# Edits in an eight-core transformer block: the second attention's entry reordered, two Relus on ScalarE for odd expert pairs, the first gate freed from the other weights

**Trace summary.** One profiled execution on the slowest core, in us unless ns is written; L12 is line 12 of the kernel. 1 busy time (PEld: TensorE's weight loads), 2 busy tenths in 40 slices (PEclk: granted clock), 3 DMA queues, 4 the chain that ended last, 5 costly groups with the idle time before them and its releaser, 6 DMA issues. The chain is left out here.

```text
span 1060.0 us, 17263 instructions; the slowest of 8 cores (1056.6 to 1060.0 us)
## 1 busy us (share of the span) xinstructions
PE 946.6 (89%) x5806; PEld 410.8 (39%) x5806; DVE 740.6 (70%) x1317; ACT 681.3 (64%) x1181; POOL 669.1 (63%) x746
## 2 busy tenths in 40 slices
PE   5879899899999998999999998898978679999947
PEld 2434333333433334333333353343433225556522
DVE  5697577777877777777776454666348848888656
ACT  4856476666666676766666764456545349999924
POOL 4978566667666676676567664554544338888834
PEclk9999999999999999999999999999989859999968
DMA  8500100010000001000000000000000000000000
GB/s 236 146 1 1 31 1 1 2 30 1 1 17 15 2 1 30 2 1 1 1 1 1 1 1 1 1 1 1 1 1 1 0 1 2 2 2 2 1 1 11
DMA packets 20008, 14.59 MB, mean 14 GB/s; under 512 B 5040, under 2 KB 17232, under 8 KB 19920
## 3 DMA queue, kind: packets, MB, share of 16 engines
q1 hardware_dynamic: 19920, 13.48, 4.8%
HBM read 10.06 MB, written 0.26 MB: 10 GB/s over the span
## 5 line engine op out<-in xcount | busy, mean ns | idle before, releaser
L775 POOL TENSOR_TENSOR HL<-H,HH 128x512 f16<-128x512 f32 x192 | 226.7, 1183 | 235.6 <-ACT HH L733 235.6
L1645 DVE TENSOR_REDUCE MX<-PS 128x2 f32<-128x1024 f32 x128 | 155.8, 1217 | 13.6 <-PE PS L1627 13.2
L721 ACT ACTIVATE SG<-PS 128x512 f32<-128x512 f32 x150 | 89.7, 598 | 104.2 <-PE PS L351 102.8
L1638 ACT ACTIVATE P<-PS 128x1024 f32<-128x1024 f32 x128 | 132.1, 1032 | 25.5 <-PE PS L1621 25.0
L1458 POOL TENSOR_TENSOR PL<-P,PH 128x512 f16<-128x512 f32 x109 | 125.3, 1173 | 31.7 <-ACT PH L1436 29.8
L848 DVE SCALAR_TENSOR_TENSOR H<-SG,PS 128x512 f32<-128x512 f32 x106 | 72.4, 683 | 100.6 <-PE PS L351 74.4
L733 ACT CAST HH<-H 128x512 f16<-128x512 f32 x192 | 117.8, 614 | 15.2 <-DVE H L848 15.0
L718 ACT ACTIVATE SG<-PS 128x512 f32<-128x512 f32 x106 | 63.0, 595 | 82.5 <-PE PS L351 82.1
L349 PE MATMUL PS<-XTH,WG 128*128 128x512 f16 x256 | 98.0, 383 | 9.5 <-issue 3.9
L349 PE MATMUL PS<-XTH,WU 128*128 128x512 f16 x256 | 98.0, 383 | 4.4 <-DVE H L848 4.3
L349 PE MATMUL PS<-HH,WD 128*128 128x512 f16 x256 | 98.7, 385 | 2.4 <-POOL HL L775 1.7
(11 more groups left out here) (260 smaller groups left out, 2081.1 us busy)
## 6 DMA issues: line engine op xcount, KB each, us to landing
WST<-in_L_ffn_Wg SPq DMA_DIRECT2D x8, 256.0 KB, 5.9
WST<-in_L_ffn_Wu SPq DMA_DIRECT2D x8, 256.0 KB, 5.7
WST<-in_L_ffn_Wd SPq DMA_DIRECT2D x8, 256.0 KB, 6.9
KR<-KQ SPq DMA_DIRECT2D x48, 32.0 KB, 1.9
QA<-KQ SPq DMA_DIRECT2D x48, 32.0 KB, 1.9
X<-in_L_attn_x SPq DMA_DIRECT2D x4, 256.0 KB, 7.4
RMD<-in_L_ffn_down_proj SPq DMA_DIRECT2D x1, 512.0 KB, 8.4
RWQ<-in_L_attn_Wq SPq DMA_DIRECT2D x1, 256.0 KB, 4.3
```

Source lines behind the costliest of these rows:

```text
L721: nc.scalar.activation(SG[:, n % 2, :], PS[:, ffn_bank(n, 0), :], ACT.Tanh, scale=0.5)\
L775: nc.gpsimd.tensor_tensor(HL[:, m % 4, :], H32[:, m % 4, :], HH[:, m % 4, :], ALU.subtract).then_inc(s["h"], 1)
L1638: nc.scalar.activation(P0[:, k % PRING, :, :], PS[:, S0_BANK:S0_BANK + 2, :], ACT.Exp, scale=float(D0) ** -0.5).then_inc(s["p32"], 1)
L1645: nc.vector.reduce_max(MX0[:, u % 2, i, 2 * pair:2 * pair + 2], PS[:, M0_BANK:M0_BANK + 2, :], AX.X)\
```

**Starting point.**

| | before |
|---|---|
| median of 3 executions | 1062.99 us (1061.81 to 1077.81) |
| profiled execution, its own time | 1061.74 us |
| profiled execution, span of the slowest core | 1060.0 us |
| span of all cores | 1056.6 to 1060.0 us |
| busy TensorE / VectorE / ScalarE / GpSimd | 946.6 / 740.6 / 681.3 / 669.1 us |
| first matmul of the FFN starts at | 12.42 us |
| first exponent of the second attention starts at | 864.41 us |
| TensorE busy, 40 to 540 us | 470.62 of 500 us, granted clock 1.00 |
| TensorE busy, 820 to 830 us | 5.57 of 10 us, granted clock 0.83 |

**Task.**

```python
# x: (2, 2048, 128) float32
x = x + 0.5 * ffn0(layernorm(x))      # 8 dense experts of 128 x 512: sum of silu(x@Wg) * (x@Wu) @ Wd
x = x + attn0(layernorm(x))           # 16 heads of 8, inside strided groups of 512 tokens
x = x + 0.5 * ffn0(layernorm(x))
x = x + 0.5 * moe(layernorm(x))       # top 2 of 16 experts
x = x + attn1(layernorm(x))           # 8 query heads of 64, one shared key/value head, 2048 keys
x = x + 0.5 * moe(layernorm(x))

def moe(x):                           # for every token and expert
    gate, up = minimum(gate, 7), clip(up, -7, 7)
    act = (up + 1.0) * gate * sigmoid(1.702 * gate)
    # out = sum over experts of score * (act @ down + bias)
```

**Patch.**

- The layer norms: VectorE instead of GpSimd makes the variance plus epsilon and the negated mean, and the small filler operation of GpSimd goes. For the last group ahead of the second attention, VectorE instead of ScalarE applies the norm.
- The MoE: for odd pairs ScalarE makes the clamped up part by two Relus, `UR = relu(BUR - up)` and `UC = relu(14 - UR)`, from which VectorE then goes on with an add in place of a max. Even pairs stay on VectorE.
- The second attention's entry: of head 1 only one maximum is early, 15 are spread over the first ten steps of head 0; of head 0 twelve are early and four come on entry. The last group's keys go to another bank of PSUM, their first two products start before the low half of the norm is there, the engines no longer wait for the values, and a small exponent ahead loads ScalarE's table.
- The weights: each weight of experts 0 and 1 is waited for by itself, the first gate waits for its own weight, the first up product for its own, the first down product for its own.
- The second attention's output norm: VectorE makes the variance plus epsilon.

```diff
-        ld_e = [sem(f"ld_e{e}") for e in range(E0)]
+        ld_e0 = [sem(f"ld_e0_{a}") for a in range(3)]
+        ld_e1, ld_e1d = sem("ld_e1"), sem("ld_e1d")
+        ld_e = [ld_e0, [ld_e1, ld_e1, ld_e1d], *[[sem(f"ld_e{e}")] * 3 for e in range(2, E0)]]
         ld_w = sem("ld_w")
         ld_c = sem("ld_c")
-        c = sems("const", "zero idn whi wlo ehi elo elod pad pool one derived vzero vone kq")
...

-            return p in (1, 2, 3, 4) or (p == 0 and g > 0)
+            return p in (1, 2, 3) or (p == 0 and g > 0) or (p == 4 and g < NG - 1)

         def nf_act(p, g):
...
-            return 2 * (nf(p, g) + 1) - (p in (0, 1, 3)) - (p == 5)
+            r = nf(p, g)
+            if chain(p) is chains["m"]:
+                return 2 * min(r + 1, NG - 1) + max(0, r + 2 - NG)
+            return 2 * (r + 1) - (chain(p) is chains["f"])

         def norm_stats(v, p, g):

             r, m = nf(p, g), chain(p)
             for i in range(TG):
-                nc.vector.bn_stats(m.bst[:, i, :], X[:, ds(g * TG + i, 1), :]).then_inc(m.sem["stats"], 1)
-            v.wait_ge(m.sem["stats"], (r + 1) * TG)
+                nc.vector.bn_stats(m.bst[:, i, :], X[:, ds(g * TG + i, 1), :]).then_inc(m.sem["bn"], 1)
+            v.wait_ge(m.sem["bn"], (2 * r + 1) * TG)
+            carry_v()
+            for i in range(TG):
+                nc.vector.bn_aggr(m.mv[:, i, :], m.bst[:, i, :]).then_inc(m.sem["bn"], 1)
+            v.wait_ge(m.sem["bn"], (2 * r + 2) * TG)
             if r:
                 v.wait_ge(m.sem["rstd"], r)
-            carry_v()
-            for i in range(TG):
-                nc.vector.bn_aggr(m.mv[:, i, :], m.bst[:, i, :]).then_inc(m.sem["agg"], 1)
+            if p == 4:
+
+                nc.vector.tensor_scalar(m.ve[:, :], m.mv[:, :, 1], 1.0 + EPS, EPS * EPS, ALU.mult, ALU.add)\
+                    .then_inc(m.sem["var"], 1)
...
+                nc.vector.tensor_scalar(m.ve[:, :], m.mv[:, :, 1], EPS, None, ALU.add).then_inc(m.sem["var"], 1)
+            if by_act(p, g):
+                if nf_act(p, g):
+                    v.wait_ge(m.sem["off"], nf_act(p, g))
+                nc.vector.tensor_scalar(m.neg[:, :], m.mv[:, :, 0], -1.0, None, ALU.mult).then_inc(m.sem["var"], 1)

...
-            pool.wait_ge(m.sem["agg"], (r + 1) * TG)
+            pool.wait_ge(m.sem["var"], var_count(p, g))
             if r:
...
-            if p == 4:
-
-                nc.gpsimd.tensor_scalar(m.ve[:, :], m.mv[:, :, 1], 1.0 + EPS, EPS * EPS, ALU.mult, ALU.add)\
-                    .then_inc(m.sem["var"], 1)
-            else:
-                nc.gpsimd.tensor_scalar(m.ve[:, :], m.mv[:, :, 1], EPS, None, ALU.add).then_inc(m.sem["var"], 1)
-            if by_act(p, g):
-                nc.gpsimd.tensor_scalar(m.neg[:, :], m.mv[:, :, 0], -1.0, None, ALU.mult).then_inc(m.sem["var"], 1)
-            pool.wait_ge(m.sem["var"], var_count(p, g))
             nc.gpsimd.tensor_tensor(m.rs[:, :], m.ve[:, :], NHALF[:, :], ALU.pow).then_inc(m.sem["rstd"], 1)
...
-                return [(1, 0), (1, 1), (1, 2)]
+                return [(1, 0), (1, 1)]
+            if n == lag + 1:
+                return [(1, 2)]
...
-            a_.wait_ge(ld_e[e], 48)
+            a_.wait_ge(ld_e[e][a], 16 * sum(part is ld_e[e][a] for part in ld_e[e]))
             nc.scalar.copy(expert_part(0, e, a), WST[:, e % 4, a, :]).then_inc(c["ehi"], 1)
...
+                            pe.wait_ge(c["elo"], 2 * e + 1)
+                        if half == 1 and n < FSTEPS and f == 0:
                             pe.wait_ge(c["elo"], 2 * e + 2)
-                            pe.wait_ge(c["elod"], e + 1)
                         bank = ffn_bank(n, half)
...
+                    if m < FSTEPS and f == 0:
+                        pe.wait_ge(c["elod"], e + 1)
                     if e == f == 0 and m:
...
+            expert_lo(v, nc.vector, 0, 0)
             norm_apply(v, 0, 0)
-            for part in range(2):
-                expert_lo(v, nc.vector, 0, part)
+            expert_lo(v, nc.vector, 0, 1)
             norm_lo(v, 0, 0, C_BANK)
...
+                m = r - 1
+                if moe_live(m, span) and up_by_act(m):
+                    a.wait_ge(s["up"], m + 1)
+                    if m > 1:
+                        a.wait_ge(s["ur2"], m // 2)
+                    nc.scalar.activation(UR[:, :], PS[:, moe_bank(m, MU_BANK), :], ACT.Relu,
+                                         bias=BUR[:, m % PAIRS:m % PAIRS + 1], scale=-1.0).then_inc(s["ur1"], 1)
+                    a.wait_ge(s["ur1"], (m + 1) // 2)
+                    if m >= 4:
+                        a.wait_ge(s["prod"], m - 3)
+                    nc.scalar.activation(UC[:, m % 4, :], UR[:, :], ACT.Relu, bias=TOP[:, 0:1], scale=-1.0)\
+                        .then_inc(s["ur2"], 1)
                 m = r - HI_LAG
                 if moe_live(m, span):
...
-            if gi is not None:
+            if gi is not None and by_act(4, gi):
                 norm_scale(a, 4, gi)
+            if gi == NG - 1:
+                nc.scalar.activation(SPARE[2][:, :], SPARE[2][:, :], ACT.Exp, scale=0.0)
...
-                if moe_live(m, span):
+                if moe_live(m, span) and not up_by_act(m):
...
+                if up_by_act(m):
+                    up_wait(v, s, m, True)
                 nc.vector.scalar_tensor_tensor(out=MH32[:, m % 2, :], in0=UC[:, m % 4, :], scalar=1.0 - LIMIT,
-                                               in1=PS[:, moe_bank(m, MB_BANK), :], op0=ALU.max, op1=ALU.mult)\
+                                               in1=PS[:, moe_bank(m, MB_BANK), :],
+                                               op0=ALU.add if up_by_act(m) else ALU.max, op1=ALU.mult)\
                     .then_inc(s["prod"], 1)
             gi = moe_routed(r, span, ROUTE)
...
                 norm_lo(v, 4, gi, C_BANK)
             gi = moe_closing(r, span, "k")
...
         early_q = {(28 + u, 1): u for u in range(EARLY)}
-        early_list = [(u, kc * TG + i) for kc in range(NG - 2) for u in range(EARLY) for i in range(TG)]
-        early_list += [(u, (NG - 2) * TG + i) for u in range(EARLY) for i in range(TG)]
-
-
-        early_count = {(35, 0): 2, (35, 1): 2, (36, 0): 2, (36, 1): 2, (38, 1): 4, (39, 1): 4, (40, 1): 3, (41, 1): 3,
-                       (42, 1): 2}
+        early_list = [(0, pos) for pos in range((NG - 1) * TG)] + [(1, 0)]
+
+
+        early_count = {(35, 0): 2, (35, 1): 1, (36, 0): 1, (36, 1): 2, (38, 1): 2, (39, 1): 3, (40, 1): 2}
         early_m, taken = {}, 0
         for at, count in early_count.items():
             early_m[at] = early_list[taken:taken + count]
             taken += count
-        order = early_list + [(u, t) for u in range(HEADS) for t in range(USTEPS) if (u, t) not in early_list]
+        entry_m = [(0, pos) for pos in range((NG - 1) * TG, USTEPS)]
+        second_m = [(1, pos) for pos in range(USTEPS) if (1, pos) not in early_list]
+        second_n = [0, 0, 1, 2, 2, 3, 4, 4, 5, 6, 6, 7, 8, 8, 9]
+        maxima_at = {}
+        for at, n in zip(second_m, second_n, strict=True):
+            maxima_at.setdefault(n, []).append(at)
+        for u in range(2, HEADS):
+            for pos in range(USTEPS):
+                maxima_at[u * USTEPS + pos - MLEAD] = [(u, pos)]
+        order = early_list + entry_m + [at for n in sorted(maxima_at) for at in maxima_at[n]]
         m_index = {at: t for t, at in enumerate(order)}

         def unit_step(n):
...
-        def att1_ready(eng):
-
-            normed(eng, 4, NG - 1)
-            eng.wait_ge(kv_s["free"], 2 * NG)
+        LAST_K, LAST_V = 2 * NG - 1, 2 * NG
+
+        def entry_pe(pe, s, kv):
+            g, norm = NG - 1, chain(4).sem
+            pe.wait_ge(moe_s["yt"], NG)
+            pe.wait_ge(norm["xthi"], NG)
+            w, x, bank = [t[:, :, :].rearrange("p r d -> p (r d)") for t in WK1], xt(4, g), PS[:, MY_BANK, :]
+            nc.tensor.matmul(bank, w[0], x[0], start=True, stop=False)
+            nc.tensor.matmul(bank, w[1], x[0], start=False, stop=False)
+            normed(pe, 4, g)
+            nc.tensor.matmul(bank, w[0], x[1], start=False, stop=True).then_inc(kv["proj"], 1)
+            pe.wait_ge(kv["hi"], LAST_K)
+            for u, pos in entry_m[:2]:
+                maximum_pe(pe, s, u, pos)
+            for i in range(TG):
+                last = split3(PS[:, C_BANK, i * D1:(i + 1) * D1], xt_tile(4, g, i), [w[:, :] for w in WV1])
+            last.then_inc(kv["proj"], 1)
+            for u, pos in entry_m[2:]:
+                maximum_pe(pe, s, u, pos)
...
+                           PS[:, C_BANK, 0:TG * D1].rearrange("p (t d) -> p t d", d=D1)).then_inc(kv["hi"], 1)
+
+        def entry_dve(v, s, kv):
+            g = NG - 1
+            for u, pos in entry_m:
+                maximum_dve(v, s, u, pos)
+            mrow_dve(v, s, 0)
+            v.wait_ge(kv["hi"], LAST_K)
+            nc.vector.tensor_tensor(KB[0:64, ds(g * GT, GT)], PS[0:64, MY_BANK, :], KA[0:64, ds(g * GT, GT)],
```

(78 more changed lines are left out.)

40 lines of the change are left out of this document (24 added, 16 removed).

**Predicted.** The prediction took TensorE as the limit over most of the span, with gains where it waits for others. Its terms, 5 + 1 + 7 + 2 + 1 = 16 us, gave 1047 us, range 1037 to 1058.

**After the run.** New time over old: 0.9864, so faster.

The kernel after takes 1049.2 us (median of 4 executions), the kernel before in the same comparison 1063.33 us. The ratio is 0.9864, with a 95% interval of 0.9819 to 0.9909: 14 us or 1.4% faster. The ratios in this document leave out executions in which a whole die ran slower, while the medians keep them; without them the two medians are 1049.19 and 1062.99 us, 13.8 us apart. In the profiled executions the slowest core went from 1060.0 to 1047.4 us (12.6 us), the median of the eight cores from 1059.0 to 1043.8 us (15.2 us).

What follows compares the result with a forecast made beforehand.

Steps and rivals of the forecast that it cites:

- the pair steps: TensorE's waits for VectorE's clamped up parts: half given to ScalarE returns about 5 us; last eight pairs may give 1 us.
- the entry: Second attention's start: shorter norm chain, fewer maxima ahead and no table load bring the first exponent about 9 us earlier, net 7.
- the start: First gate, which waits 3.75 us, last for the down weight's low half on GpSimd: 2 us gained, the norm's chain remaining.
- the norms: Shorter norm chains and output norm elsewhere in the kernel: 1 us gained.
- the crowded first steps of head 0: Second attention: head 1's fifteen maxima in ten steps, 10 us of VectorE work, fill that engine; 2 us taken back.
- The table load: Second attention's entry: ScalarE's 1.28 us load leaves the path, part of the first exponent coming about 9 us earlier.
- The strongest way to the other side: Mixed FFN and MoE steps: two Relus delay ScalarE's high-half casts, 24 us lost, 1071 us; slower by over 2% chance 0.03.

**Why the prediction was right, although its terms were sized wrongly.**

The forecast was 1047 us, in a range of 1037 to 1058 us; 1049.2 us were measured. The sum of 16 us was close to the 14.1 us measured, and its largest term was the largest in the runs too. But that the sum came so close is in part luck: the pair steps were put at 6 us and gave under 1 on a single core, while the entry, the start and the norms gave more than forecast there.

**The main cause: the entry of the second attention.** The forecast made it the largest term, 9 us at the first exponent less 2 us for the crowded first steps of head 0, 7 us. With the entry as before put back alone the kernel took 1057.59 us instead of 1049.2, so that the entry makes 8.4 us of the 14.1 us. On one core the stretch from the last low half of the pair steps ahead of this attention to its ninth exponent took 40.36 us with the old entry and 30.68 us with the new one, 9.7 us. The old entry was 2.1 us later at the low half of the last norm (forecast 1.5 us), 1.7 us more at the keys' cast, 4.2 us more at head 0's last row maximum, as VectorE made nine maxima behind the cast instead of four, and 1.3 us more at the first exponent, the table load. These are the steps that the forecast named, and they sum to 9.3 us, for which it had 9. What it had too large is the price of the crowded steps: 2 us were taken off, and the entry lost nothing of its lead from the first exponent to the ninth. With only the old early maxima put back into the new entry the kernel took 1055.67 us, 6.5 us lost, but in another way: there all of the early maxima stand ahead of the keys' product, which started at 847.24 us instead of 838.07 us (one core). So this run shows what maxima in front of the last keys can cost, and not how the 9.3 us of the old entry are shared between head 1's maxima and the rest; that they are most of the 4.2 us is an estimate from the count of maxima, five more at 0.67 us each or 3.4 us, four of them of head 1.

**The table load.** The forecast took its 1.28 us off the path, through the small exponent ahead. It did leave the path, but with that exponent taken out the kernel takes 1049.31 us, and the load runs at 842.23 us, ahead of the first exponent at 846.52 us. It was held before because it carried the waits for scores and keys, of which the new entry has only the one for the scores, in the exponent itself. The Trainium skill, "ScalarE: Activation LUTs", section "What ACT_TABLE_LOAD costs", gives 1283 ns for a load, which the rows agree with (1.28 us), and a drain that makes every switch 2.66 us; in this kernel the exponent of before started at 864.41 us, 0.01 us after the load's end at 864.40, so here no such drain stood behind the load, and in the kernel without the small exponent the cast ahead of the load ended at 842.22 us, 0.01 us before it, so that none stood ahead of it either.

**The pair steps: the step that failed.** The forecast said that with half of the up parts on ScalarE about 5 us of the 8.4 us of waiting come back, and 1 us more in the last eight pairs. Without the Relus the kernel took 1048.57 us, no longer than with them, and the median core 1046.1 against 1043.8 us. On one core TensorE's waits for the up part fell from 9.7 to 7.2 us, and those for GpSimd's low halves rose from 4.9 to 7.2 us: 14.6 us of waiting became 14.4 us. The waits weren't spread evenly over the pairs (7 of 14 went, but only 2.5 of 9.7 us), and what was taken away was largely met again at the next engine. A likely reason, which no run tests, is that ScalarE's two Relus of 0.69 and 0.72 us stand ahead of the high half that GpSimd needs. In the first 32 pairs of that core the Relus gained 1.4 us where 5 were forecast, and in the last eight pairs, for which 1 us of gain was forecast, they lost 0.8 us (48.19 against 47.35 us behind the last exponent). The kernel's time shows nothing of either.

**The start: undersized on a core.** The forecast was 2 us. With the old waits for the weights the first gate of one core started at 13.03 instead of 10.10 us, and this core's span was 3.2 us longer, 1044.9 against 1041.7 us. The kernel's time changed by 1.1 us only.

**The norms: 1 us was forecast**, as a small gain everywhere. With these operations back on GpSimd one core was 3.3 us late by the end of the first group, had 2.1 us of that back over the next 568 us, as the small operations on VectorE delay the first attention's maxima, and was 3.9 us late at the end (1045.0 against 1041.1 us); the median core was 2.2 us late. The median was 1052.63 us, with executions at 1048.44 and 1052.83 us, and in the profiled one, the fastest, the slowest core was 0.7 us ahead of that of the kernel after (1046.7 against 1047.4 us), so that the net size stays open.

**The strongest way to the other side**, that two Relus in each of 20 odd pairs delay the high halves by 24 us, didn't come: ScalarE, busy for 704.6 of 1047.4 us with them, had idle time for most of them, and only 2.3 us of new waiting for the low halves behind them showed in the first 32 pairs.

**Why 16 us of terms, and 15.2 us in the median core, are 14.1 us of time.** The time is that of the slowest core. Before, the slowest of the profiled execution was 1.0 us above the median (1060.0 and 1059.0 us), after it 3.6 us (1047.4 and 1043.8 us). The last section shows why.

**What to carry to other kernels.**

Work that is made early on an engine with time to spare is only free while nothing urgent comes behind it in the order of either engine that it uses; ask of each early piece what stands behind it when the last input lands. Before counting a wait as gained by taking half of the work away, look at how the waiting is spread over the pieces and which engine is met next. Where a time is that of the slowest of several cores and the clock differs from core to core, read each term also in one core with the same clock, or the gains of 1 to 3 us vanish or double.

**What the runs showed of the hardware.**

The same program, with the same wait, gets a low clock on some cores and not on others. In the kernel after TensorE waits 2.03 us for a maximum of the first attention, on core 1 up to 189.16 us and on core 4 up to 190.22 us. Stretches of core 1 and core 4 (busy us by engine, granted clock, DMA), core 1 first:

```profile
191.00:194.00 3.00, 3.00 (x20) 1.09 (x22) 1.82 (x2) 3.00 (x7) 2.85 (x4) 1.00 0.00 0
```

```profile
191.00:194.00 3.00, 3.00 (x8) 0.91 (x6) 0.91 (x1) 1.60 (x3) 2.86 (x4) 0.50 0.02 5
```

The granted clock is 1.00 on core 1 (the level of 2.4 GHz) and 0.50 on core 4 (1.2 GHz), where 8 matmuls ran instead of 20. Five of the eight cores had this stretch in the profiled execution, and their lead over the kernel before fell by 1.7 to 1.8 us between the 64th and the 96th low half of the FFN. In the kernel before the wait at this place was 1.7 us on all eight cores, and none of them fell there. With the norm operations back on GpSimd the wait was 1.7 us again, and again none of the eight fell there. In the six kernels with these operations on VectorE 26 of 48 cores lost the 1.7 us there, in the two without them none of 16. The Trainium skill, "TensorE: Matmul & The Clock Gate", section "What's actually happening", names the same two levels and says that how busy TensorE has been recently chooses between them; the rows agree in the levels, and what separates the cores here is not shown.

At the end it happens again, 1041 to 1045 us, core 4 of the kernel after:

```profile
1041.00:1045.00 4.00, 2.01 (x7) 0.73 (x5) 0.69 (x1) 0.60 (x1) 0.00 (x0) 0.50 0.00 0
```

By the page of cores the two slowest of the kernel after are the two with the lowest mean clock, and the fastest has the highest:

```profile
core 1: 1041.1 us, clock 0.976
...
core 4: 1047.3 us, clock 0.964
...
core 6: 1047.4 us, clock 0.964
core 7: 1044.1 us, clock 0.972
```

So 6.3 us lie between two cores that do the same work, almost half of the whole gain. And executions of one kernel can lie 4.4 us apart: that with the norm operations on GpSimd took 1048.44 and 1052.83 us.
